# Region attention of the third layer: gathers issued from three queues, first scores placed ahead of the last evictions

## The edit

The eight gathers of keys of a pair are divided: SyncE keeps those of the first region, ScalarE issues the four of the second region between its evictions (only the first four pairs are still wholly SyncE's). Of the eight gathers of values, SyncE takes the first two of the first region, and GpSimd keeps six. SyncE's two wait, in its own queue, until the values of pair u-4 are done. The banks of the convolution's parts are exchanged, and TensorE computes the scores of pairs 0 and 1 once the third part is evicted, ahead of the wait for the fourth. Four semaphores of the diagonal matrices become one.

```diff
@@ sp_gather2
                 if wait:
                     sp.wait_ge(*scored2.at(img, u - KS + 1))
                 sp.dma_start(q2g[s][:, :, :, 0:TOK2]..., q2_dram[:, bass.ds(2 * u, 2)]...).then_inc(kq2_in[s].sem, 16)
-                for i in range(2):
+                for i in range(1 if wait else 2):
                     for t in range(TOPK):
                         sp.dma_start(k2g[s][:, i, t], ...).then_inc(kq2_in[s].sem, 16)
-
+                if wait:
+                    sp.wait_ge(*pv2_done.at(img, u - VS + 1))
+                for t in range(SPV):                                   # SPV = 2
+                    sp.dma_start(v2g[TOK2 * (t % 2):TOK2 * (t % 2) + TOK2, s, 0, t // 2],
+                                 v2_dram[bass.ds(ids[t], 1)].rearrange("r t c -> (r t) c")).then_inc(v2_more[s].sem, 16)
@@ pool_gather2
                 for i in range(2):
-                    for t in range(TOPK):
+                    for t in range(SPV * (1 - i), TOPK):
                         pool.dma_start(v2g[...], v2_dram[...]).then_inc(v2_in[s].sem, 16)
@@ pe_attend2
-                a, b, base = n // 2, n % 2, 4 - 4 * (n % 2)
+                a, b, base = n // 2, n % 2, 4 * (n % 2)
...
-                pe.wait_ge(*v2_in[v].at(img, 128 * nth))
+                pe.wait_ge(*v2_in[v].at(img, 16 * (8 - SPV) * nth))
+                pe.wait_ge(*v2_more[v].at(img, 16 * SPV * nth))
+                pe.sem_inc(passed, 1)
...
-            pe.wait_ge(*dw2_evac_a.at(img, 4))
-            pe.wait_ge(*dw2_evac_v.at(img, 4))
-            pe.sem_inc(passed, 1)
-            score(0, 0, 1)
-            score(1, 1, 1)
+            for n in (3, 4):
+                pe.wait_ge(*dw2_evac_a.at(img, n))
+                pe.wait_ge(*dw2_evac_v.at(img, n))
+                pe.sem_inc(passed, 1)
+                if n == 3:
+                    score(0, 0, 1)
+                    score(1, 1, 1)
@@ act_attend2
+            def gather(u, k):
+                act.sem_inc(passed, 1)
+                ids = numbers(ACTE, (2 * u + 1) * TOPK, TOPK, REG2)
+                act.wait_ge(*scored2.at(img, u - KS + 1))
+                for t in range(TOPK):
+                    act.dma_start(k2g[k][:, 1, t], k2_dram[:, bass.ds(ids[t], 1)]...).then_inc(kq2_in[k].sem, 16)
+
+            def lap(n, more=True):
+                for k in range(KS):
+                    u, s = KS * n + k, k % 2
+                    exp(u, s)
+                    turned(u - 2, s)
+                    summed(u - 3, (k - 3) % 2)
+                    if more:
+                        gather(u + KS, k)
...
             exp(0, 0)
+            gather(KS, 0)
             exp(1, 1)
+            gather(KS + 1, 1)
             exp(2, 0)
             turned(0, 0)
+            gather(KS + 2, 2)
             exp(3, 1)
             turned(1, 1)
             summed(0, 0)
-            with act.Fori(1, NP2 // 2 - 1) as n:
...
+            gather(KS + 3, 3)
+            with act.Fori(1, NP2 // KS - 1) as n:
+                lap(n)
+            lap(NP2 // KS - 1, more=False)
```

More of the change, by code:

```diff
@@ L14 @@
 U32 = mybir.dt.uint32
-SP, POOL = mybir.EngineType.SP, mybir.EngineType.Pool
+SP, POOL, ACTE = mybir.EngineType.SP, mybir.EngineType.Pool, mybir.EngineType.Activation
 P = 128
@@ L38 @@
 KS = 4
+SPV = 2
 LAPS = (REG0 - 1) // (2 * VS)
@@ L415, in build_blocks @@
         kq2_in = [stage(f"kq2_in{s}", 16 * 9 * NP2 // KS) for s in range(KS)]
-        v2_in = [stage(f"v2_in{s}", 16 * 8 * NP2 // VS) for s in range(VS)]
+        v2_in = [stage(f"v2_in{s}", 16 * (8 - SPV) * NP2 // VS) for s in range(VS)]
+        v2_more = [stage(f"v2_more{s}", 16 * SPV * NP2 // VS) for s in range(VS)]
         scored2 = stage("scored2", NP2)
@@ L438, in build_blocks @@
         res_in = stage("res_in", 32)
-        diag_made = [stage(f"diag_made{k}", 1) for k in range(4)]
+        diag_made = stage("diag_made", 4)
         om_mm = [stage(f"om_mm{l}", 2 * NR[l]) for l in range(2)]
@@ L731, in lap @@
                            last=last and n >= 2 * VS - 1, done=done, aside=aside(n))
-            pe.wait_ge(*diag_made[0].at(img, 1))
+            pe.wait_ge(*diag_made.at(img, 1))
             pe.wait_ge(*v_padded[0].at(img, R0))
@@ L848, in turn @@
                     sums(r.next(0), p, 2)
-            pe.wait_ge(*diag_made[2].at(img, 1))
+            pe.wait_ge(*diag_made.at(img, 3))
             pe.wait_ge(*edges_made.at(img, 2))
@@ L920, in lap @@
                     turn(u, s)
-            pe.wait_ge(*diag_made[3].at(img, 1))
+            pe.wait_ge(*diag_made.at(img, 4))
             pe.wait_ge(*v_padded[1].at(img, R2))
@@ L1030, in turned @@
                 act.activation(pt2[0:HK2, s], bank[0:HK2, 2 + s, 0:2 * P].rearrange("p (c n) -> p c n", c=2), ACT.Copy).then_inc(pt2_evac.sem, 1)
-            act.wait_ge(*v_padded[1].at(img, R2))
-            act.wait_ge(*qk_out[1].at(img, 32 * R2))
-            act.wait_ge(*v_out[1].at(img, 16 * R2))
             for n in range(4):
-                a, b, base = n // 2, n % 2, 4 - 4 * (n % 2)
+                a, b, base = n // 2, n % 2, 4 * (n % 2)
                 act.wait_ge(*dw2_mm.at(img, n + 1))
@@ L1047, in summed @@
                 act.activation(o2[:, s], bank[:, 4 + s, 0:C], ACT.Copy).then_inc(o2_evac.sem, 1)
+            def gather(u, k):
[3 more added lines that the diff above has]
+                for t in range(TOPK):
+                    act.dma_start(k2g[k][:, 1, t], k2_dram[:, bass.ds(ids[t], 1)].rearrange("p r a t -> p (r a) t")).then_inc(kq2_in[k].sem, 16)
+            def lap(n, more=True):
[6 more added lines that the diff above has]
+                        gather(u + KS, k)
+            act.wait_ge(*idx_in[1].at(img, 16))
+            act.wait_ge(*qk_out[1].at(img, 32 * R2))
+            act.wait_ge(*v_out[1].at(img, 16 * R2))
             exp(0, 0)
+            gather(KS, 0)
             exp(1, 1)
+            gather(KS + 1, 1)
             exp(2, 0)
             turned(0, 0)
+            gather(KS + 2, 2)
             exp(3, 1)
@@ L1350, in dve_diag @@
                     dve.tensor_scalar(d[:, t, a, :], ident, w[:, a, t:t + 1], None, ALU.mult)
-            dve.drain().then_inc(diag_made[k].sem, 1)
+            dve.drain().then_inc(diag_made.sem, 1)
         def dve_project(dve, img, l):
@@ L1462, in weights @@
                 dve.scalar_tensor_tensor(v3(w2p[:, s]), v3(e2[:, s]), rz2[:, s:s + 1], gw(u), ALU.mult, ALU.mult).then_inc(weighted2.sem, 1)
-            dve.wait_ge(*v_padded[1].at(img, R2))
-            dve.wait_ge(*qk_out[1].at(img, 32 * R2))
-            dve.wait_ge(*v_out[1].at(img, 16 * R2))
             for n in range(4):
-                a, b, base = n // 2, n % 2, 4 - 4 * (n % 2)
+                a, b, base = n // 2, n % 2, 4 * (n % 2)
                 dve.wait_ge(*dw2_mm.at(img, n + 1))
@@ L1487, in dve_attend2 @@
             dve.wait_ge(*gw_in.at(img, 32))
+            dve.sem_inc(passed, 1)
+            dve.wait_ge(*v_padded[1].at(img, R2))
+            dve.wait_ge(*qk_out[1].at(img, 32 * R2))
+            dve.wait_ge(*v_out[1].at(img, 16 * R2))
+            dve.sem_inc(passed, 1)
             logits(0, 0)
```

## The program it belongs to

```python
# x: (8, 56, 56, 256), ws = 7: S = 64 regions, ntok = 49 tokens each, TOPK = 4
_, topk_idx = jax.lax.top_k(A_r, t)                      # 4 regions for each region
gather = jax.vmap(lambda a, i: a[i])
k_g = (gather(k, topk_idx) * gwt[..., None, None]).reshape(B, S, t * ntok, C)
v_g = (gather(v, topk_idx) * gwt[..., None, None]).reshape(B, S, t * ntok, C)
attn = jax.nn.softmax(jnp.einsum('bswc,bskc->bswk', q, k_g) * scale, axis=-1)
out = jnp.einsum('bswk,bskc->bswc', attn, v_g)
vdw = _dwconv(v.reshape(B * S, ws, ws, C), dw_kernel, dw_bias).reshape(B, S, ntok, C)
out = out + vdw
```

## The kernel as it stood

| | us |
|---|---|
| median of 3 runs | 13849.0 |
| lowest and highest run | 13833.3, 13852.66 |
| the profiled execution's own time | 13840.94 |
| its span | 13839.3 |
| TensorE busy | 11401.5 (82%) |
| VectorE busy | 9723.4 (70%) |
| ScalarE busy | 5360.1 (39%) |
| GpSimd busy | 4738.2 (34%) |

### Profiler output for the unedited kernel

The page is one execution under the profiler, slowest core; times in us unless marked ns, Lnnn a source line. Parts: engine busy times, 40 slices in busy tenths (PEclk is TensorE's granted clock), DMA queues, the critical chain, the costliest instruction groups (busy, mean ns, idle before and its releaser), DMA issues. The chain is left out here.

```text
span 13839.3 us, 284546 instructions
## 1 busy us (share of the span) xinstructions
PE 11401.5 (82%) x84552; PEld 7463.7 (54%) x84552; DVE 9723.4 (70%) x27618; ACT 5360.1 (39%) x14852; POOL 4738.2 (34%) x5984
## 2 busy tenths in 40 slices
PE   6889778887888878888788887889878897788978
PEld 3655446554565545655456554555545554365546
DVE  4988369783698736977379764897539885498841
ACT  3642246422463224632256222562226522265222
POOL 1235422354223442244422434224332253322533
PEclk9989789897899989999799997989978898798988
DMA  2100421004220042100422004210142101411022
GB/s 83 54 30 1 104 83 55 23 1 113 77 57 18 4 119 76 56 12 14 121 68 61 1 28 120 63 54 1 38 122 57 48 1 50 118 54 43 1 67 65
DMA packets 1113377, 746.52 MB, mean 54 GB/s; under 512 B 590450, under 2 KB 1051458, under 8 KB 1108162
## 3 DMA queue, kind: packets, MB, share of 16 engines
q1 hardware_dynamic: 1011442, 600.08, 15.9%
q0 software_dynamic: 65536, 103.01, 2.7%
q10 hardware_dynamic: 35280, 28.93, 0.6%
HBM read 522.58 MB, written 208.75 MB: 53 GB/s over the span
## 5 line engine op out<-in xcount | busy, mean ns | idle before, releaser
L1525 DVE MATCH_REPLACE8 scratch<-scratch 128x256 f32<-128x256 f32 x6272 | 2500.8, 413 | 0.0
L1521 DVE MAX8 scratch<-scratch 128x8 f32<-128x256 f32 x6272 | 2189.9, 414 | 333.5 <-ACT scratch L1117 331.7
L1739 POOL TENSOR_TENSOR scratch<-scratch 128x256 f32<-128x256 f32 x1568 | 1141.7, 728 | 3257.0 <-ACT scratch L1125 3257.0
L545 POOL DMA_DIRECT2D xnp<-v_dram x2048 | 1062.5, 519 | 743.9 <-issue 348.3
L1683 DVE TENSOR_TENSOR scratch<-scratch,bank 128x2240 f32<-128x2240 f32 x448 | 1112.6, 2483 | 258.6 <-ACT scratch L1252 132.5
L955 PE MATMUL bank<-w3s,xnp 128*120 128x256 bf16 x9072 | 1128.9, 275 | 154.1 <-ACT diag_g L1089 58.6
L955 PEld LDWEIGHTS bank<-w3s,xnp 128*120 128x120 bf16 x9072 | 985.4, 135 | 294.6 <-issue 294.6
L661 PE MATMUL bank<-mat,scratch 128*128 128x128 f32 x3136 | 710.7, 312 | 438.1 <-POOL scratch L1739 423.6
L1129 ACT ACTIVATE scratch<-bank 128x256 f32<-128x256 f32 x1568 | 596.6, 381 | 1119.6 <-PE bank L661 1068.4
L688 PE MATMUL bank<-vpad,diag 128*128 128x448 f32 x2016 | 992.3, 629 | 24.2 <-ACT att L1137 17.3
L1379 DVE TENSOR_SCALAR scratch<-bank,bias 128x392 f32<-128x392 f32 (+1 forms) x360 | 232.0, 652 | 999.4 <-PE bank L622 990.6
(11 more groups left out here) (250 smaller groups left out, 24732.7 us busy)
## 6 DMA issues: line engine op xcount, KB each, us to landing
scratch<-k_dram SPq DMA_DIRECT2D x1568, 64.0 KB, 1.9
scratch<-v_dram SPq DMA_DIRECT2D x1568, 64.0 KB, 2.2
xnp<-v_dram POOLq DMA_DIRECT2D x2048, 49.0 KB, 2.3
scratch<-k_dram SPq DMA_DIRECT2D x1024, 49.0 KB, 2.2
diag_g<-k_dram SPq DMA_DIRECT2D x1024, 49.0 KB, 2.1
scratch<-in_x SPq DMA_DIRECT2D x63, 448.0 KB, 8.7
res_dram<-att SPq DMA_DIRECT2D x16, 1568.0 KB, 6.9
q_dram<-scratch SPq DMA_DIRECT2D x56, 448.0 KB, 2.5
```

The source lines that it names most:

```text
L545: pool.dma_start(v2g[TOK2 * (t % 2):TOK2 * (t % 2) + TOK2, s, i, t // 2], v2_dram[bass.ds(ids[i * TOPK + t], 1)].rearrange("r t c -> (r t) ...
L1521: dve.max(best[:, s, j, 8 * k:8 * k + 8], src[:, j]).then_inc(step, 1)
L1525: dve.match_replace(rem[:, s, j], best[:, s, j, 8 * k:8 * k + 8], src[:, j], REMOVED).then_inc(step, 1)
L1739: pool.tensor_tensor(ee[:, j, :], ee[:, j, :], er[:, j, :], ALU.subtract).then_inc(kept.sem, 1)
```

## Forecast, written ahead of the run

SyncE's queue was taken to bound the third layer's attention, falling from 5.75 to 5.15 us per pair. Per image 26 x 0.6 - 2 = 13.5 us, times 8, 108 us, gave 13745 us, range 13675 to 13815.

## Measured

The kernel needs nearly the same time, 0.47% less.

| | before | after |
|---|---|---|
| median, us | 13850.8 (6 runs) | 13787.6 (6 runs) |
| lowest to highest, us | 13833.3 to 13868.7 | 13779.9 to 13798.0 |
| ratio to before | | 0.9953, 95% interval 0.9943 to 0.9963 |
| the profiled execution's span, us | 13839.3 | 13778.2 |
| GpSimd busy, us | 4738.2 | 4469.1 |

The kernel is 63 us faster by the medians, where 106 us had been forecast (13745 against 13850.8); the time lies inside the range.

What follows compares the result with a forecast made beforehand.

Steps and rivals of the forecast that it cites:

- SyncE's queue sets the pace before: Third layer's attention: SyncE's key gathers, query load, register loads and waits bound each pair, mean 5.75 us from pair 4 to 31.
- The new order: SyncE's queue: pair u's value gathers wait for pair u-4's values, next keys behind; (6.9 + 3.3) / 2 = 5.1 us per lap.
- SyncE's first wait for values: Start of the attention stage: this wait, for values ending near 1592 us, gives back the early scores' about 2 us.
- The early scores: Start of the attention stage: earlier first scores bring their logits about 2 us forward.
- ScalarE has room for its gathers: ScalarE per pair: about 1.4 us of work plus four issues and four registers, some 3 us, so it fits.
- The rival of the prediction: ScalarE's gathers stretch each attention lap to 6.0 us: 56 us slower, 13905 us; chance of slower by over 0.2% 0.07.
- the 1.3 us worked out from the first layer's: SyncE's queue per pair: two added value gathers, at 0.67 us spacing and 0.47 us for one, cost 1.3 us.

## Looking back

### Why the prediction was right in its direction and mechanism, and two terms mis-sized

The main cause of the measured 63 us (ratio 0.9953, 0.9943 to 0.9963): four of the eight key gathers of a pair left SyncE's queue, and two value gathers left GpSimd's. SyncE's distance from pair to pair fell from 5.79 to 5.32 us (means of eight images), from pair 5 to pair 31 26 x 0.465 = 12.1 us per image. Neither queue alone would do. With SyncE issuing all eight key gathers and the two value gathers, its distance was 6.94 us and the kernel took 14137 us, 2% above before. With all values back on GpSimd it took 13862 us, a ratio to before of 1.0002: GpSimd then needed 5.72 us per pair. The stage is bound by instruction streams that issue gathers, and the second stood right behind the first.

The whole of it, as means of eight images: 12.1 us from the pace, less 4.0 us because pair 5 is issued later, plus 1.3 us because the last values come 15.5 us behind SyncE's last query load instead of 16.8. That is 9.3 us, and the stage is 9.25 us shorter, where 13.5 had been forecast. The forecast was in the range with a pace that was nearly right because two errors in it cancelled, and with a start that was mis-sized.

Point by point:

- *SyncE's queue sets the pace before, 5.75 us per pair.* Right, but with GpSimd's queue directly behind it, at 5.72 us per pair in the first image of the old kernel; the prediction said of that queue only that it gets shorter. The page "Perfetto Trace Analysis" of the Trainium skill, section "DMA Optimizations", says that balancing DMAs over the engines that can issue them may help where descriptor generation is the limit. The trace agrees, with the reserve that the value gathers had to be balanced as well.
- *The new order, values waited for in front of the next keys, limits two laps to 6.9 + 3.3 us, 5.1 us each, taken as 5.15.* The mechanism was right: about every second pair waits in this way, and two laps with such a wait take 10.6 us, 5.30 each, over the eight images. From the end of the values it is 0.16 us until SyncE reacts, 0.81 of value gathers (1.3 had been put in), 1.25 of registers (1.1), 2.6 of query load and keys (0.6 + 1.9), and 2.57 from the last key gather to the scores (2.0); the lap's own part is 3.19 us (3.3). That the sum came within 0.2 us of a lap is in part luck: the gathers were put in too long and the landing too short. This term was 0.6 x 26 = 15.6 us and measured 12.1.
- *SyncE's first wait for values gives back the 2 us of the early scores.* By this sentence the two cancel, but the sum still takes off 2 us, with no source for them. In the old kernel SyncE issued pair 5 at 56.5 us from the start of the convolution, in the new one at 60.6, 4.0 us later (means of eight), because it stood in front of the values of pair 0 with the keys of pair 5 behind them. This is twice what the sum took off. The 1.3 us at the other end the prediction did not have at all; they differ much by image, from a gain of 5.7 us to a loss of 2.2.
- *The early scores bring the logits about 2 us forward.* Right: the first exponential starts 50.1 us after the convolution does, against 51.9 before (means of eight). The values gained nothing from it, because ScalarE's first gather stands ahead of its second exponential, which now follows the first after 2.8 us instead of 1.0. The timeline of the changed kernel shows it:

```profile
1581.66 1.93 ACTq L1061 DMA_DIRECT2D scratch<-k_dram  x4
...
1583.69 0.46 ACT L1036 ACTIVATE scratch<-scratch 128x196 f32<-128x196 f32 x1 [2.30 <-issue]
...
1587.48 1.97 PE L907 MATMUL bank<-xnp,scratch 98*64 98x256 f32 x8 [2.75 <-ACT scratch L1040]
```

The first values start 56.7 us after the convolution does, against 56.3 before. With the scores moved back alone they start after 58.6 us, with ScalarE's gathers left out and the scores early after 55.8 us, so both halves are seen in the traces. In the time of the whole kernel the scores' part was not seen: with them moved back it took 13785.9 us, no different within some 25 us.

- *ScalarE has room for its gathers.* Right in the main: its four issues take 1.9 us, and TensorE waits 49.7 us per image for keys from DRAM at the scores and 5.0 us for ScalarE at the values (0.2 us before). In the first image these waits stand at the first values and at the last three pairs, not in the steady laps. The rival of the prediction, laps stretched to 6.0 us by ScalarE's gathers, did not come about; they took 5.32.
- About 1 us per image went back in the output projection behind the stage, 22.7 us instead of 21.6; no run says why.
- The change also moved three waits of ScalarE and VectorE (for the padded values, the queries and keys, and the values in DRAM) from ahead of the convolution's evictions to behind them. No run tested them alone. Nothing of them is seen in the length of the convolution: 43.9 us before, 43.1 after, and 44.1 to 44.8 in the other kernels that have the waits in the new place (means of eight images).

Where the rest of the forecast went was shown by one more run. With SyncE's two value gathers put behind the next pair's keys, from registers already loaded, and nothing else changed, the kernel took 13628.6 us (0.9834, 0.9821 to 0.9847). The position of this wait in three pairs of four had cost 165 us by the ratios, more than the change had gained: 6.9 us per image at the start of the stage, where the keys of the next pair stood behind it, and 0.39 us on each pair. The page "DMA: Bandwidth & Descriptors" of the Trainium skill, section "Anatomy of one DMA — SWDGE (gpsimd) path", states that DMA engines do not wait on semaphores and that the wait is on the issuing sequencer. The trace agrees: the keys of pair 5, which had nothing to wait for, were issued 12.1 us behind those of pair 4 in the first image, and 3.6 us with the wait out of their way.

### What to carry to other kernels

When work moves to another queue, write down what each queue then holds per turn, also the one that was second: here 5.75 and 5.72 us stood behind each other, and relieving the first alone gave nothing. Then ask what stands behind every new wait in an in-order queue; put waits for late events behind loads that are wanted early, and price the first turns of the loop apart from the steady ones.

### What the runs showed of the hardware

- Register loads in SyncE's stream are a large part of its turn. With eight numbers in one group, the branches and the waits, 1.16 to 1.67 us lie between its last gather and the next query load (mean 1.29); in the kernel before, which has one wait less per pair, it was 0.99 to 1.50 (mean 1.12). With four numbers it is 0.94 to 1.34 (mean 1.07), and a second small group per pair costs 0.75 us more. Dropping four numbers per pair was worth 39 us in the whole kernel.
- Two value gathers hold SyncE 0.82 us and 0.19 us of gap, 1.0 us, not the 1.3 us worked out from the first layer's. A single one took 0.315 us (median between 1600 and 1700 us) against 0.469 us there. Its rows are 49 to a gather instead of 64; that this is the reason was not tested.
- GpSimd issues a gather in 0.52 us and has 0.85 to 1.25 us between two pairs; with all eight gathers on it, two gaps of 3.8 and 3.4 us came on top between 1620 and 1745 us. The kernel before has them too, 3.77 and 3.43 us at the same two pairs. The profile names no releaser for them, and no run took them apart.
- The eight matmuls of a pair's scores take 1.58 us where the granted clock is 0.50 (1.2 GHz; from 1641.2 to 1642.7 us in the changed kernel) and 0.90 us where it is 1.00 (2.4 GHz; from 1645.7 to 1646.5). Both levels alternate inside this stage.
